# A global context block in float32: shorter GpSimd adds, more adds on DVE, earlier loads, and stores split by channel half

**Trace summary.** The page is one execution under the profiler, slowest core; times in us unless marked ns, Lnnn a source line. Parts: engine busy times, 40 slices in busy tenths (PEclk is TensorE's granted clock), DMA queues, the critical chain, the costliest instruction groups (busy, mean ns, idle before and its releaser), DMA issues.

```text
span 1294.2 us, 7776 instructions
## 1 busy us (share of the span) xinstructions
PE 998.8 (77%) x2192; PEld 429.8 (33%) x2192; DVE 1123.9 (87%) x1733; ACT 557.6 (43%) x663; POOL 544.2 (42%) x102
## 2 busy tenths in 40 slices
PE   8978677896868877777877878878688787887830
PEld 4433333433333333333333333333333333333310
DVE  6979799797989979799797998979889798997960
ACT  2344335353443535435353444534435344353551
POOL 0064280824609064280723709145090550906327
PEclk9989899897989989899898888989899898998975
DMA  9989899999999999999999999999999999999989
GB/s 360 420 318 406 339 414 408 426 409 427 428 425 427 426 425 427 427 426 427 427 426 427 428 425 428 426 428 427 427 427 426 429 425 428 426 427 422 424 343 405
DMA packets 76106, 537.64 MB, mean 415 GB/s; under 512 B 5152, under 2 KB 5408, under 8 KB 15136
## 3 DMA queue, kind: packets, MB, share of 16 engines
q1 hardware_dynamic: 75104, 536.89, 99.2%
q10 hardware_dynamic: 960, 0.26, 0.1%
HBM read 268.70 MB, written 268.44 MB: 415 GB/s over the span
## 4 chain that ended last, share of the span: by engine, by line
DVE 40%; DMA 32%; PE 14%; POOL 5%; issue 4%; ACT 3%; POOLq 0%; SPq 0%; DVEq 0%; ACTq 0%
DVE products L344 18%; DMA xs<-in_x_dram 17%; DMA out_dram<-xs 15%; DVE logits L336 12%; PE logits L245 11%; DVE exps L347 10%; POOL xs L212 5%; PE mapped L255 2%; ACT exps L287 2%; ACT xs L300 1%; POOLq L77 0%; DVE pools L362 0%; DVE smalls L354 0%; DVE xs L381 0%; SPq L152 0%
## 5 line engine op out<-in xcount | busy, mean ns | idle before, releaser
L245 PE MATMUL logits<-xs,neg_w 128*128 128x512 f32 x2048 | 968.3, 630 | 123.8 <-ACT exps L287 84.0
L212 POOL TENSOR_SCALAR xs<-xs,context 128x2048 f32<-128x2048 f32 x96 | 543.5, 5671 | 741.1 <-DVE xs L381 741.1
L245 PEld LDWEIGHTS logits<-xs,neg_w 128*128 128x128 f32 x2048 | 399.9, 201 | 679.4 <-issue 489.8
L287 ACT ACTIVATE exps<-logits,neg_max 128x1024 f32<-128x1024 f32 (+1 forms) x259 | 286.0, 1104 | 629.8 <-DVE products L344 586.2
L344 DVE SCALAR_TENSOR_TENSOR products<-xs,exps 128x1024 f32<-128x1024 f32 (+1 forms) x259 | 476.6, 1840 | 3.2 <-ACT exps L287 3.2
L336 DVE TENSOR_SCALAR_CACHE_REDUCE logits<-logits,neg_b 128x1024 f32<-128x1024 f32 (+1 forms) x259 | 329.6, 1273 | 86.4 <-PE logits L245 86.4
L347 DVE SCALAR_TENSOR_TENSOR exps<-xs,exps 128x1024 f32<-128x1024 f32 (+1 forms) x259 | 311.8, 1204 | 0.0
L300 ACT ACTIVATE xs<-xs,context 128x2048 f32<-128x2048 f32 x128 | 252.5, 1991 | 76.9 <-DVE context L374 76.9
L255 PE MATMUL mapped<-pooled,w2T 128*128 128x1 f32 x128 | 29.4, 351 | 126.5 <-DVE pools L362 126.5
L255 PEld LDWEIGHTS mapped<-pooled,w2T 128*128 128x128 f32 x128 | 28.5, 328 | 139.3 <-issue 139.3
L287 ACT ACTIVATION_READ_ACCUMULATOR exps<-logits,neg_max 128x1 f32 x259 | 49.9, 193 | 0.0
(11 more groups left out here) (15 smaller groups left out, 13.5 us busy)
## 6 DMA issues: line engine op xcount, KB each, us to landing
out_dram<-xs SPq DMA_DIRECT2D x126, 2048.0 KB, 22.0
xs<-in_x_dram SPq DMA_DIRECT2D x110, 2048.0 KB, 24.5
xs<-in_x_dram SPq DMA_DIRECT2D x34, 1024.0 KB, 22.0
out_dram<-xs SPq DMA_DIRECT2D x4, 1024.0 KB, 4.8
xs<-in_x_dram SPq DMA_DIRECT2D x4, 512.0 KB, 9.9
xs<-in_L_conv_w_dram ACTq DMA_DIRECT2D x1, 256.0 KB, 8.4
neg_w<-in_L_conv_w_dram ACTq DMA_DIRECT2D x1, 1.0 KB, 4.3
neg_b<-in_L_conv_b_dram ACTq DMA_DIRECT2D x1, 0.5 KB, 6.7
```

What stands on the lines that cost most here:

```text
L212: nc.gpsimd.tensor_scalar(to_add(n, g, 1), to_add(n, g, 1), context[:, n % ROUND, 1:2], None, ALU.add).then_inc(second_half_added, 1)
L245: last = nc.tensor.matmul(logits[:, c % LOGIT_BUFS, lo - first:lo - first + BANK], neg_w1[:, h:h + 1].to_broadcast([P, P]), resident(n, lo ...
L287: nc.scalar.activation(exps[:, c % EXP_BUFS, 0:end - first], logits[:, c % LOGIT_BUFS, 0:end - first], ACT.Exp, bias=neg_max[:, i:i + 1], ...
```

**Old kernel.**

- median of 3 runs: 1296.64 us (1295.69 to 1297.03)
- profiled execution, its own time: 1296.94 us
- span of its profile: 1294.2 us
- DVE busy: 1123.9 us (87%)
- TensorE busy: 998.8 us (77%)
- ScalarE busy: 557.6 us (43%)
- GpSimd busy: 544.2 us (42%)
- moved by DMA: 537.64 MB, mean 415 GB/s

**Computes.**

```python
def reference(x, w1, b1, w2, b2):             # x: (16, 256, 128, 128)
    xf = x.reshape(n, c, h * w)
    logits = einsum('ncs,c->ns', xf, w1) + b1
    attn = softmax(logits, axis=-1)
    pooled = einsum('ncs,ns->nc', xf, attn)
    ctx = einsum('oc,nc->no', w2, pooled) + b2
    return x + ctx[:, :, None, None]
```

**Modification.** GpSimd adds 1024 columns per instruction, not 2048. DVE adds the second half of three groups after sample 0 (not two), of all eight after the last sample, and of two after the others. Group 0 is loaded in four pieces of 512 columns, each with a semaphore of its own. Loads 13 to 19 stand one store behind the store that frees their slot, and load 20 directly behind it; before, they stood two behind. Every store is two transfers, second channel half first.

```diff
-    URGENT = 2
+    BANKS = GROUP // BANK
 
     def load_in_pieces(j):
-        return j < 2 or j % GROUPS == GROUPS - 1
-    def store_by_halves(j):
-        return j == 0 or j == LAST * GROUPS
-    def stores_of(j):
-        return HALVES if store_by_halves(j) else 1
+        return j == 1 or j % GROUPS == GROUPS - 1
+    def urgent(n):
+        return 3 if n == 0 else GROUPS if n == LAST else 2
+    def urgent_before(n):
+        return sum(urgent(i) for i in range(n))
 
     def queued(j):
-        return 1 if j >= LAST * GROUPS else 2
+        if j == SLOTS + GROUPS - 1:
+            return 0
+        return 1 if j < SLOTS + GROUPS or j >= LAST * GROUPS else 2
...
             def load(j):
                 s = j % SLOTS
+                if j == 0:
+                    for b in range(BANKS):
+                        piece(j, b * BANK, (b + 1) * BANK, bank_loaded[b])
+                    return
...
-                if j == 0:
-                    piece(j, 0, BANK, first_bank_loaded)
-                piece(j, BANK if j == 0 else 0, PIECE, slot_loaded[s])
+                piece(j, 0, PIECE, slot_loaded[s])
...
             def store(j):
-                if store_by_halves(j):
-                    for h in (1, 0):
-                        wait_added(n, g, h)
-                        sp.dma_start(out_v[:, n, h, cols], xs[:, s, h, :]).then_inc(slot_stored[s], DONE)
-                    return
-                for h in range(HALVES):
+                for h in (1, 0):
                     wait_added(n, g, h)
-                sp.dma_start(out_v[:, n, :, cols], xs[:, s]).then_inc(slot_stored[s], DONE)
+                    sp.dma_start(out_v[:, n, h, cols], xs[:, s, h, :]).then_inc(slot_stored[s], DONE)
...
             for n in range(SAMPLES):
-                pool.wait_ge(urgent_half_added, (n + 1) * URGENT)
-                for g in range(URGENT, GROUPS):
-                    nc.gpsimd.tensor_scalar(to_add(n, g, 1), to_add(n, g, 1), context[:, n % ROUND, 1:2], None,
-                                            ALU.add).then_inc(second_half_added, 1)
+                if urgent(n) < GROUPS:
+                    pool.wait_ge(urgent_half_added, urgent_before(n + 1))
+                for g in range(urgent(n), GROUPS):
+                    for lo in range(0, GROUP, PIECE):
+                        part = to_add(n, g, 1)[:, lo:lo + PIECE]
+                        last = nc.gpsimd.tensor_scalar(part, part, context[:, n % ROUND, 1:2], None, ALU.add)
+                    last.then_inc(second_half_added, 1)
...
             def add_urgent(n):
                 dve.wait_ge(context_ready, n + 1)
-                for g in range(URGENT):
+                for g in range(urgent(n)):
```

More of the change, by code:

```diff
@@ L54, in load_in_pieces @@
     def load_in_pieces(j):
-        return j < 2 or j % GROUPS == GROUPS - 1
-    def store_by_halves(j):
-        return j == 0 or j == LAST * GROUPS
-    def stores_of(j):
-        return HALVES if store_by_halves(j) else 1
+        return j == 1 or j % GROUPS == GROUPS - 1
[3 more added lines that the diff above has]
+        return sum(urgent(i) for i in range(n))
     def queued(j):
-        return 1 if j >= LAST * GROUPS else 2
+        if j == SLOTS + GROUPS - 1:
+            return 0
+        return 1 if j < SLOTS + GROUPS or j >= LAST * GROUPS else 2
     def turn(j):
-        return j // SLOTS + 1
+        return j // SLOTS + (j % SLOTS > 0)
     def second_pieces(j):
@@ L74, in stores_signalled @@
     def stores_signalled(j):
-        return DONE * sum(stores_of(i) for i in range(j % SLOTS, j + 1, SLOTS))
+        return DONE * HALVES * (j // SLOTS + 1)
     with ExitStack() as ctx:
@@ L117, in context_block_kernel @@
         w2_copied = sem("w2_copied")
-        first_bank_loaded = sem("first_bank_loaded")
+        bank_loaded = [sem(f"bank_loaded{b}") for b in range(BANKS)]
         slot_loaded = [sem(f"slot_loaded{s}") for s in range(SLOTS)]
@@ L169, in wait_added @@
                     sp.wait_ge(first_half_added, n * GROUPS + g + 1)
-                elif g < URGENT:
-                    sp.wait_ge(urgent_half_added, n * URGENT + g + 1)
+                elif g < urgent(n):
+                    sp.wait_ge(urgent_half_added, urgent_before(n) + g + 1)
                 else:
-                    sp.wait_ge(second_half_added, n * (GROUPS - URGENT) + g - URGENT + 1)
+                    sp.wait_ge(second_half_added, n * GROUPS - urgent_before(n) + g - urgent(n) + 1)
             def store(j):
@@ L227, in wait_loaded @@
                 j = n * GROUPS + g
-                if j == 0 and at < PIECE:
-                    pe.wait_ge(first_bank_loaded if at == 0 else slot_loaded[0], DONE)
+                if j == 0:
+                    pe.wait_ge(bank_loaded[at // BANK], DONE)
                 elif at == 0:
```

**Forecast.** The prediction took the kernel to be bound by its transfers almost everywhere, with about 35 us of holes. Gains of 6 + 4 + 1.5 + 1.5 = 13 us from a level of 1296.6 gave 1283.5 us, between 1276 and 1292.

**Effect.** Run time stayed within half a per cent, down by 0.32%.

The changed kernel takes 1292.38 us (median of 8 runs, 1290.67 to 1294.14) against 1296.88 us before (8 runs, 1295.69 to 1297.85): the ratio is 0.9968, with a 95% interval of 0.9959 to 0.9977. That is 4.5 us faster, where 13 us were forecast from a level of 1296.6.

What follows compares the result with a forecast made beforehand.

Steps and rivals of the forecast that it cites:

- Filling the hole at 144 to 156 us: Transfers there drop to 341, then 113 GB/s; two 2 MB loads put before the waiting store fill it: 6 us.
- Half of DVE's wait for GpSimd back: DVE's first multiply beside GpSimd's adds waits 14 us per sample; instructions half as long return some 6 us per sample.
- way to a slower end: Half add on GpSimd costs 3.7 us, adds hold DVE 44 us per sample, not 34; near 1340 us; slower 0.07.
- DVE then closes most of the hole at 1240 us: From 1240 to 1260 us transfers run at 292 GB/s, 6.3 us lost; DVE, with less wait, wins back 4 us.
- Stores of half the size at full speed: All stores: halves move the same rows of 8 KB, so 427 GB/s is kept, no loss.
- The tail: Last stores, paced by GpSimd's 32.6 us of adds: DVE adds eight groups in about 10 us, transfers alone bind: 1.5 us.
- The start: Earlier start of loads and the third DVE add after sample 0, made while DVE idles: 1.5 us.
- The rest: From 260 to 1160 us transfers bind the kernel, 426 GB/s at a full DMA share.

**Why the prediction was wrong.**

The main cause of the gain is the shorter GpSimd add. With it alone the kernel took 1289.1 us, 8.0 less than the kernel before beside it (ratio 0.9938, 0.9925 to 0.9951). The forecast was 1283.5 us, a gain of 13; the whole change gained 4.5 us. By the traces, what failed above all was a term put at nothing: that stores split by channel half, two transfers of 1 MB instead of one of 2 MB, keep 427 GB/s. In the trace of the whole change the transfers lost 6.0 us between 1160 and 1240 us, and the 4 us booked right behind that stretch came to 1.1. The 3 us booked for the start and the tail came to 0.2. How much of this the timed medians carry is not settled, as told below; and even the short adds alone, at 8.0 us, are short of 13. Step by step:

**Filling the hole at 144 to 156 us (6 us forecast, by issuing loads earlier).** The hole was filled: that stretch went from 227 to 421 GB/s, worth 5.5 us, and another 2 us were won from there to 460 us. But the credit is not the loads'. With the earlier loads alone the hole was filled just the same, and the kernel took 1295.7 us against 1297.1, 1.4 us gained. The contexts came at DVE's pace as before, the first seven 77.66 us apart, the stores waited for them, and from 180 to 460 us the transfers ran at 416 GB/s instead of 422, which gave back 3.9 us. With the short adds alone the hole was filled as well (428 GB/s) with no load moved, because the second context came at 140 us instead of 150. And with only the order of loads put back in the whole change the kernel took 1292.8 us, against 1292.4.

**Half of DVE's wait for GpSimd back, 6 us per sample.** More than forecast: in each chunk of 1024 pixels DVE multiplies twice, and the first multiply fell from 1840 to 1230 ns in the mean, 158.1 us over 16 samples, some 10 us each. The forecast's way to a slower end, a half add that costs much more than half and so slows DVE, was met in part of its condition (3371 ns for 1024 columns, 5671 for 2048, so 40 us of adds per sample instead of 34), but those adds no longer hold DVE, and the slower end didn't come.

What changed is who waits. Before, GpSimd made one long add per chunk of DVE, and both took 5.80 us; after, it makes one short add per chunk, and both take 3.50 us. With DVE idle the short add took 2.82 us, so GpSimd now spends 0.7 us more on each beside DVE, while the ten first multiplies from 83 to 118 us took 1292 ns in the mean: 0.1 us of a wait of 2.3 was left, where half had been counted on.

The Trainium skill, "SBUF — State Buffer", section "SBUF: two separate sides", says that DVE instructions with two SBUF inputs and GpSimd instructions that read SBUF share a pair of ports as an exclusive lock: whichever starts first holds it for its whole instruction, and the other blocks. The trace agrees with it on the first multiply beside a long add (3491 ns from 82 to 112 us of the kernel before, 1216 without an add). It does not agree on the rest, and the measurement decides: the second multiply, with two SBUF inputs too, took 1214 ns in that same stretch, while GpSimd's adds followed each other without a gap; and with short adds 2.4 us of multiplies and an add of 2.82 us went into 3.50 us.

**DVE then closes most of the hole at 1240 us (4 us).** With the short adds alone that stretch went to 384 GB/s from 292, worth 4.3 us, but the 25 us behind it ran at 376 GB/s against 419 and took back 2.5, so 1.8 were left. In the whole change the stretch went only to 315 GB/s, 1.1 us. DVE no longer ran behind the loads, in either of the two: from 1080 us on TensorE waited for loads, 16.9 us in the whole change and 17.2 with the short adds alone, 2.9 before. What differs is when the last load came. The transfers of the whole change ran at 385 GB/s from 1160 to 1220 us, 424 before and 420 with the short adds alone. The mapping of the fourteenth sample's pooled vector to its context had still begun 5.8 us ahead of before (1086.87 against 1092.63 us); the last load was then issued only 1.8 us ahead (1215.82 against 1217.64) and the last context came 2.6 us ahead (1248.1 against 1250.7). With the short adds alone they came 6.9 and 11.0 us ahead (1210.75 and 1239.7), and with whole stores put back into the whole change 4.8 and 8.9 us (1212.82 and 1241.8, in an execution of 1289.15 us).

**Stores of half the size at full speed (no loss forecast).** In the traces the slow stretch goes with split stores, in the sample whose loads stand only one store behind the store that frees their slot: five kernels with both ran at 381 to 401 GB/s there, four with whole stores at 416 to 424, and the one with split stores and loads two stores behind at 426. What it costs in time is not settled. Split stores added to short adds left the median at 1289.6 us against 1289.1, and whole stores put back into the whole change gave 1293.3 us, in two clumps around 1288.4 and 1294 us. The parts besides the short adds give back about 3 us together; taking back the split stores, the earlier loads or the DVE adds one at a time (1293.3, 1292.8 and 1292.4 us) returned none of it that stands out of the spread. So which part costs the 3 us of the median, and why one kernel's times form two clumps, stays open: only one execution of each kernel has a profile.

**The tail (1.5 us for DVE's adds).** Nothing. Before, the last stretch already ran at 419 GB/s (1260 to 1285 us): from the last context, written at 1250.7 us, to the end took 43.5 us with GpSimd adding, and 43.5 us after (1248.1 to 1291.6) with DVE done in 9.7. In two kernels with short adds and whole stores it took 45.4 us, whether GpSimd or DVE made the last adds. With the DVE adds taken back alone the kernel took 1292.4 us, the same as the whole change.

**The start (1.5 us).** The third DVE add and the earlier loads changed the speed from 78 to 120 us from 387 to 389 GB/s, 0.2 us. Two kernels whose first group comes in four pieces and in three took 1292.8 and 1291.4 us, within their spread.

**The rest.** The transfers do bind the middle: 426 and 427 GB/s from 260 to 1160 us, before and after, with 124 us less of DVE work in it.

**What to carry to other kernels.**

Where transfers and an engine run at nearly the same pace (here 78.6 us per sample for 33.55 MB at 427 GB/s, and 77.7), filling a hole in the transfers by reordering gives little as long as the stores wait for an engine that is no faster, and a faster engine may fill the hole by itself; run each part alone before a hole is credited to one of them. Look at the pace of a repeated mark in the chain of waits; if it doesn't move, the time comes back as slower transfers further on. And a change of transfer size is a term of the sum: look at its price where the fewest transfers are queued, not only in the steady middle. Where GpSimd works beside DVE's multiplies, try instructions so short that one fits beside each chunk of DVE's work (here 2.82 us beside 3.50).

**What the runs showed of the hardware.**

- A GpSimd add of 1024 float32 columns took 3371 ns, of 2048 columns 5671 ns: halving the instruction cost 19% of GpSimd's time (6.74 against 5.67 us per group) and freed DVE's multiply of nearly all its wait (3491 ns down to 1292 beside the adds). With DVE idle the cost was only 4% (2 x 2.82 against 5.43 us); the rest is time that GpSimd now spends beside DVE. That DVE's wait would go so completely had not been expected.
- With stores split by channel half and loads one store behind, the DMA share fell while SyncE still waited for a store to land; it issued the next load at 1163.24 us. Windows of the kernel after (stretch and length in us, busy us of TensorE, its weight loads, DVE, ScalarE and GpSimd, granted clock, DMA share, GB/s):

```profile
1160.00:1161.50 1.50, 0.00 (x0) 0.00 (x0) 1.50 (x3) 0.46 (x1) 0.00 (x0) 1.00 1.01 426
1161.50:1163.00 1.50, 0.00 (x0) 0.00 (x0) 1.31 (x3) 0.94 (x3) 0.00 (x0) 0.92 0.78 328
1163.00:1164.50 1.50, 0.00 (x0) 0.00 (x0) 1.50 (x3) 0.00 (x0) 0.00 (x0) 0.50 0.78 295
```

  The DMA share falls from 1.01 to 0.78. The Trainium skill, "DMA: Bandwidth & Descriptors", section "Queues, rings and completion order", says that one transfer is spread over up to 16 engines with a ring each. That would let some run dry while another still holds up the store; the share fits it, but no run here shows single engines.
- TensorE was also slower right after its longest wait for a load in the last two samples. In the kernel after it had stood 3.77 us idle for a load before 1221.74 us, and the granted clock was 0.50 in the next 3.5 us (1.2 GHz, the lower of its two levels); one chunk of logits took 6.59 us. In the kernel before, a chunk at a clock of 1.00 (2.4 GHz) took 3.69 us. The windows after, then before, with the same columns:

```profile
1221.50:1225.00 3.50, 3.26 (x4) 1.51 (x5) 0.16 (x2) 2.20 (x3) 0.00 (x0) 0.50 1.02 360
1225.00:1228.50 3.50, 3.50 (x6) 1.39 (x5) 0.14 (x1) 0.00 (x0) 0.00 (x0) 0.63 1.03 430
```

```profile
1156.50:1160.50 4.00, 3.95 (x10) 1.83 (x11) 3.71 (x7) 1.33 (x4) 0.00 (x0) 1.00 1.01 428
```
